# Inverse softmax denominators spread over the partitions by a DMA through DRAM, and one packed table of inputs, in a kernel on eight cores

## The chip, the cores and the metric

One Trainium2 chip, all 8 cores. Each core computes 8 of the 64 sequences; the cores don't talk to each other. The metric is the device time in microseconds of the slowest core, the median of several executions. Before the change the median of three is 196.16 us (195.16 to 196.51).

## What is computed

An audio tower of three parts on x (64 sequences of 256 rows of 64 channels), in float32:

```python
# 1: weights over a sliding window of 9 rows, 248 tokens are left
score = einsum('nwsu,u->nws', tanh(qry[:, :, None, :] + key + b), v)
h = einsum('nwsc,nws->nwc', x_win, softmax(score, axis=2))
# 2: attention with 8 heads of 64 channels on the layer norm of h
scores = einsum('bshc,bthc->bsth', q, k) * SCALE
A = softmax(scores, axis=2)
u = einsum('bsth,bthc->bshc', A, val).reshape(B, S, H * C)
h = h + u @ Wout + bout
# 3: eight experts 64 -> 256 -> 64, weighted by the softmax of the two best gates
h = h + sum over e of combine[e] * (relu(n2 @ W1[e].T + b1[e]) @ W2[e].T + b2[e])
```

## The kernel before

A core works on four pairs of sequences (p = 0 to 3), with one sequence (b = 0, 1) in each half of the partitions or in each half of the columns. It is a program of five instruction streams, one for each engine (TensorE, or PE; VectorE, or DVE; ScalarE, or ACT; GpSimd, or POOL; SyncE, or SP, which issues the DMAs). Every stream is a list of named stages written out by hand, such as `score(1, 7)` (pair 1, piece 7), and each stage waits for semaphores: `filled[step]` counts the PSUM results that TensorE has finished, `drained[step]` the ones that another engine has read out. `PE_ORDER` gives each TensorE stage its PSUM bank, and a stage first waits until the earlier users of its bank have been drained. A stream runs strictly in its order: whoever waits holds up all that stands behind it.

The stages of one pair, with the lines of the profile:

- Window weights: `keys_queries` (L1106), sums on DVE or POOL (L298), tanh on ACT (L519), `window_scores` (L1040), softmax, `window_spread` (L1071), `window_sum` (L1017).
- First layer norm: `h_rows` (L1080), squares, sums, `root` on POOL (L363), `norm1` (L677), transposes (L910).
- Attention: two `gram` (L952), eight `row_max` (L968, read by DVE at L736), two `maxima` (transposes at L904, a copy at L525, a small DMA at L323 of the negated maxima into a row of g), eight `score` (L940, exponentials at L412), four `attend_sum` (L1004), copied into `ut` by ACT (L420). `project` (L1028) multiplies with the output weights.
- Second norm, `gate`, eight `layer1` (L929, ACT at L396), four `layer2` (L992, ACT at L405), two `expert_rows` (transposes at L904), weighed by DVE (L711) and summed on POOL or, for the last pair, on DVE (L719 to L724). Then the store of the pair (L340).

The softmax's denominators: each `attend_sum` also yields the sum of the exponentials, in partitions 63 and 127 of `ut`, for 8 (b, head pair) columns of 248 tokens. SP's `denominators(p)` (L332) waits for all four copies and gathers these 2 x 8 rows into `den`, 16 partitions of 248. DVE's `invert(p)` takes the reciprocal (L688) and splits it by two subtractions (L691) into three parts that bfloat16 products carry exactly. TensorE's `inverses(p, b)` (L1127) spreads the 16 rows over 128 partitions: 8 products for each b, 16 a pair, 64 in all, with a 0-1 matrix `pick` as weights. DVE's `normalise(p, b)` (L700) multiplies the result in PSUM with `ut` into `utn` (128 partitions of 992), and `project(p)` reads `utn`.

The first loads: ACT's queue has the weights `kq_w`, the small `tok` and x transposed (`xt`) of pair 1; SP's has `xt` of pair 0, the constants in two pieces, the maps, the rest of `xt`, and the rows of x (`xin`). `keys_queries(p)` waits for its `xt`.

The source and the destination of the gather of denominators, for comparison with the change:

```python
sp.dma_start(den[:, :], ut[C - 1:128:C, p % 2, :, :, :])   # 16 x 248 <- 2 x 8 x 248
```

## Time and profile before

| | us |
|---|---|
| median of three runs | 196.16 |
| the profiled execution | 195.6 |
| its span on the slowest core (first to last instruction) | 193.8 |
| TensorE busy | 177.0 (91%) |
| DVE busy | 116.8 (60%) |
| ACT busy | 115.8 (60%) |
| POOL busy | 38.1 (20%) |
| time on the chain that ended last: PE | 79% |
| DMA on that chain | 4% |

The page of the profile sums the span up, and in further views the trace lists groups of instructions by line, the busy time of each engine in chosen stretches, who waited for whom, and the chain of work that ended last. In the last one each piece is released by the one ahead of it, so time taken from a piece can come off the span. A record of a product in float32 is half of it (two records for one product).

### The profile page before, as it was taken

To read this page: it belongs to the slowest core of one execution; us is meant where nothing else is said; L and a number is where in the kernel's file an instruction comes from. 1 tells how busy PE (TensorE), PEld (TensorE's weight loads), DVE (VectorE), ACT (ScalarE), POOL (GpSimd) and SP (SyncE) were. 2 spreads that over 40 slices of the span, in tenths; PEclk is the share of its full clock that TensorE was granted. 3 is DMA by queue.
4 is the path that set the end of the run, shared out by engine and by line. 5 is a ranking of instruction groups with operands and counts; after the bars stand their busy time and mean duration, and the time that the engine had idled before them with its cause. 6 is when DMAs were issued, how large, how long until landed. Compare 5 with 4: busy or idle time off the path is not lost.

```text
span 193.8 us, 3729 instructions; the slowest of 8 cores (192.0 to 193.8 us)
## 1 busy us (share of the span) xinstructions
PE 177.0 (91%) x1544; PEld 87.5 (45%) x1544; DVE 116.8 (60%) x189; ACT 115.8 (60%) x167; POOL 38.1 (20%) x54
## 2 busy tenths in 40 slices
PE   5398788889999999999999999999999999999950
PEld 2285664353434454553444444443454454364320
DVE  5564748985648987517796583024166848449183
ACT  3158647566859662878873528558591288568510
POOL 3006526600020002100000000206132019309200
PEclk9999999999999999999999999999999999999995
DMA  5992000000000000000000000000001000000000
...
DMA packets 3353, 4.57 MB, mean 24 GB/s; under 512 B 1048, under 2 KB 2568, under 8 KB 3336
## 3 DMA queue, kind: packets, MB, share of 16 engines
...
q10 hardware_dynamic: 432, 0.26, 0.5%
q8 instruction: 12, 0.20, 0.4%
q14 instruction: 5, 0.04, 0.1%
...
## 4 chain that ended last, share of the span: by engine, by line
PE 79%; DVE 4%; POOL 4%; DMA 4%; ACT 3%; issue 3%; ACTq 0%; DVEq 0%; POOLq 0%
PE psum L940 14%; PE psum L1004 14%; PE psum L992 13%; PE psum L929 13%; PE psum L904 4%; DMA xt<-in_xT 4%; PE psum L1028 4%; PE psum L968 3%; POOL tanh L298 3%; ACT tanh L519 2%; PE psum L1127 2%; PE psum L1106 2%; PE psum L952 2%; PE psum L1080 2%; PE psum L882 1%
## 5 line engine op out<-in xcount | busy, mean ns | idle before, releaser
L736 DVE TENSOR_REDUCE mx<-psum 128x4 f32<-128x992 f32 x32 | 36.8, 1185 | 9.1 <-PE psum L968 9.0
L412 ACT ACTIVATE prob<-psum 124x992 f32<-124x992 f32 x32 | 30.9, 997 | 8.2 <-PE psum L940 5.9
L396 ACT ACTIVATE hid<-psum 128x992 f32<-128x992 f32 x32 | 30.5, 997 | 3.8 <-PE psum L929 3.5
L940 PE MATMUL psum<-g,nst 64*124 64x496 f32 x128 | 30.6, 588 | 0.1
L929 PE MATMUL psum<-n2st,w1g 64*128 64x496 f32 x128 | 30.4, 590 | 0.0
L363 POOL TENSOR_TENSOR stat<-stat,power 124x4 f32<-124x4 f32 x8 | 8.1, 1012 | 111.6 <-DVE stat L670 111.6
L1004 PE MATMUL psum<-prob,nn 124*64 124x496 f32 x128 | 28.8, 584 | 0.0
L992 PE MATMUL psum<-hid,w 128*64 128x496 f32 x128 | 28.6, 583 | 0.0
L405 ACT ACTIVATE yt<-psum,biases 128x496 f32<-128x496 f32 x16 | 10.7, 675 | 19.5 <-PE psum L992 19.5
L711 DVE TENSOR_TENSOR yw<-psum,comb 124x1024 f32<-124x1024 f32 x8 | 9.7, 1223 | 13.6 <-PE psum L904 13.6
L420 ACT ACTIVATE ut<-psum 128x496 f32<-128x496 f32 x16 | 9.1, 580 | 12.2 <-PE psum L1004 12.2
L929 PEld LDWEIGHTS psum<-n2st,w1g 64*128 64x128 f32 x128 | 11.1, 187 | 9.4 <-issue 6.2
L992 PEld LDWEIGHTS psum<-hid,w 128*64 128x64 f32 x128 | 8.8, 136 | 13.8 <-issue 12.4
L940 PEld LDWEIGHTS psum<-g,nst 64*124 64x124 f32 x128 | 11.0, 183 | 8.7 <-issue 5.2
L1004 PEld LDWEIGHTS psum<-prob,nn 124*64 124x64 f32 x128 | 8.4, 136 | 14.0 <-issue 13.0
L298 POOL TENSOR_TENSOR tanh<-kq 128x261 f32<-128x261 f32 x18 | 11.0, 647 | 14.3 <-PE psum L1040 14.3
L968 PE MATMUL psum<-nst,g 64*128 64x248 bf16 x128 | 12.0, 271 | 1.1 <-DVE mx L736 0.5
L700 DVE TENSOR_TENSOR utn<-psum,ut 128x992 f32<-128x992 f32 x8 | 9.3, 1189 | 5.0 <-PE psum L1127 4.9
L968 PEld LDWEIGHTS psum<-nst,g 64*128 64x128 bf16 x128 | 5.3, 95 | 12.7 <-issue 6.7
L369 POOL TENSOR_TENSOR yw<-yw 124x512 f32<-124x512 f32 x6 | 8.0, 1329 | 15.3 <-DVE yw L711 15.2
L519 ACT ACTIVATE tanh<-tanh,tok 128x756 f32<-128x756 f32 (+1 forms) x6 | 9.2, 1554 | 1.2 <-POOL tanh L298 1.2
L1106 PE MATMUL psum<-xt,kq_w 128*128 128x256 f32 x16 | 7.0, 583 | 3.0 <-DMA xt<-in_xT 3.0
...
## 6 DMA issues: line engine op xcount, KB each, us to landing
...
out<-xt SPq DMA_DIRECT2D x4, 124.0 KB
...
```

The lines of the kernel that those rows point to most:

```text
L298: return engine.tensor_tensor(steps_of(to, [SKEWED + 1, n], [WIN, SPAN], [1, WIN]), steps_of(query, [1, n], [WIN, SPAN], [1, WIN]), steps_ ...
L396: nc.scalar.activation(hid[:, e, :, :], banks_of(f"l1_{e}", p)[:, :, 0:PAIR], ACT.Relu).then_inc(drained[f"l1_{e}"], 1)
L405: nc.scalar.activation(yt[:, ep, :], bank_of(f"l2_{ep}", p)[:, 0:PAIR], ACT.Identity, bias=b2[:, ep:ep + 1]).then_inc(drained[f"l2_{ep}"], 1)
L412: nc.scalar.activation(prob[0:HALF, prob_slot(p, i), :].rearrange("p (k n) -> p k n", k=2), banks_of(f"s{i}", p)[0:HALF, :, 0:PAIR], ACT.E ...
L519: nc.scalar.activation(of, of, ACT.Tanh, bias=tok[:, 1:2]).then_inc(tanh_done, 1)
L736: V.tensor_reduce(to[:, :, :, b], banks_of(f"mx{i}", p)[:, :, 0:PAIR].rearrange("p r (k s) -> p r k s", k=2), AX.X, ALU.max).then_inc(drai ...
L929: last = mm(banks_of(f"l1_{e}", p)[:, c, 0:PAIR], w1[rows, e, :], tokens(n2st[rows, p % 2]), start=True, stop=True)
L940: last = mm(banks_of(f"s{i}", p)[0:HALF, par, 0:PAIR], nst[rows, p % 2, b, tt, 0:HALF], g[rows, p % 2, four, :, b * TOKENS:(b + 1) * TOKEN ...
L968: last = mm(banks_of(f"mx{i}", p)[:, par, TOKENS * k:TOKENS * k + TOKENS], hi_half(g[rows, p % 2, four, k, at:at + 128]), keys, start=True ...
L992: last = mm(bank_of(f"l2_{ep}", p)[64 * par:64 * par + 64, 0:PAIR], w2[:, 2 * e + c, :], hid[:, e, c, :], start=(c == 0), stop=(c == 1))
L1004: last = mm(bank_of(f"av{i}", p)[64 * par:64 * par + 64, 0:PAIR], nn[0:HALF, p % 2, 2 * b + tt, 0:C], prob[0:HALF, prob_slot(p, 2 * i + tt ...
L1106: last = mm(bank_of("kq", p)[:, LENGTH * k:LENGTH * k + LENGTH], kq_w[:, k, :], xt[:, p, :], start=True, stop=True)
```

## The change

Four things change.

1. The spreading. After the reciprocal, which is no longer split, SP writes `rden` (16 x 248) to a DRAM tensor `inverses` (`keep_inverses`), waits for that write, and reads it back into `inv`, 128 partitions of 1984 elements (`spread_inverses`): 64 partitions get the first 8 rows, 64 the other 8. `normalise(p, b)` multiplies `ut` by `inv` in place, both in SBUF. The products of `inverses`, `pick` and `utn` are gone. `invert(p)` waits until the read of the pair before has landed, `spread_inverses(p)` until the pair before is normalised.
2. The inputs `kq_w`, `xt`, `tok`, the constants and the rows of x come as one DRAM tensor `table`, in five loads of whole columns. Load 0 (`kq_w`, `xt` of pair 0, `tok`, 516 columns) stands first on SP's queue, load 1 (`xt` of pair 1, `tmap`, `ident`, 512 columns) alone on ACT's.
3. `prob` has 8 slots instead of 6. The last pair's experts come in three groups, (0, 1), (2) and (3), so a third `expert_rows`, `weigh` and `expert_sum` follow. `keep_warm(1)` has 6 products instead of 4.
4. All streams are written in another order; POOL has `sums(3)` ahead of `root(0, 0)`.

```diff
-PROBS = 6
+PROBS = 8
...
+TABLE, LOADS = {}, [0]
+for _group in ((("kq_w", 4 * C), ("xt0", LENGTH), ("tok", 4)),
+               (("xt1", LENGTH), ("tmap", 2 * C), ("ident", 128)),
+               (("xt2", LENGTH), ("xt3", LENGTH)),
+               (("centre", C), ("spread", 256), ("band", 128), ("lower", 64), ("rankmax", 8),
+                ("x0", 4 * C)),
+               (("x1", 4 * C), ("x2", 4 * C), ("x3", 4 * C))):
...
-        utn = sb("utn", [128, 2, HP, TOKENS])
+        inv = sb("inv", [128, 2, HP, TOKENS])
...
+        def experts_of(p, pp):
+
+            return ((0, 1), (2,), (3,))[pp] if p == LAST else (2 * pp, 2 * pp + 1)
...
+        def load(eng, n):
+
+            cols = slice(LOADS[n], LOADS[n + 1])
+            eng.dma_start(table[:, cols], io["table"][:, cols]).then_inc(table_loaded[n], 16)
...
-            sp.dma_start(xt[:, 0, :], xt_v[:, 0, :]).then_inc(xt_loaded[0], 16)
-            sp.dma_start(const[:, 0:CONST_FIRST], io["const"][:, 0:CONST_FIRST]).then_inc(tmap_loaded, 16)
+            load(sp, 0)
             sp.dma_start(maps_in, io["maps"]).then_inc(maps_loaded, 16)
...
+            load(sp, 2)
+            load(sp, 3)
...
+            def keep_inverses(p):
+
+
+                hold(sp, inv_loaded, 16 * p)
+                hold(sp, den_inverted, p + 1)
+                sp.dma_start(io["inverses"], rden[0:2 * HEADS, :]).then_inc(inv_kept, 16)
+
+            def spread_inverses(p):
+
+
+                until_drained(sp, "maps", 0)
+                hold(sp, filled["products"], 1)
+                hold(sp, normalised, 2 * p)
+                hold(sp, inv_kept, 16 * (p + 1))
+                rows = io["inverses"]
+                sp.dma_start(inv[:, :, :, :].rearrange("p b h s -> p (b h s)"),
+                             bass.AP(rows.tensor, rows.offset, [[HEADS * TOKENS, 2], [0, C], [1, HEADS * TOKENS]])
+                             ).then_inc(inv_loaded, 16)
...
-            sums(2); root(0, 0); root(1, 0); sums(3); root(2, 0); root(0, 1); root(3, 0); root(1, 1); root(2, 1)
+            sums(2); sums(3); root(0, 0); root(1, 0); root(2, 0); root(0, 1); root(3, 0); root(1, 1); root(2, 1)
...
             def attn_sums(p, i):
 
-                until_drained(act, f"rb{i // 2}", p - 2)
+                until_filled(act, "op", p - 2)
...
             def invert(p):
 
-                if p >= 1:
-                    until_filled(dve, latest(p - 1, "rb0", "rb1"), p - 1)
+                hold(dve, inv_loaded, 16 * p)
                 dve.wait_ge(den_loaded[p % 2], 16 * (p // 2 + 1))
-                link(V.reciprocal(rden[0:16, :], den[:, :]))
-                for n in range(2):
-                    whole = rden[32 * n:32 * n + 16, :]
-                    ins = V.tensor_tensor(rden[32 * n + 32:32 * n + 48, :], whole, hi_half(whole), ALU.subtract)
-                    if n == 0:
-                        link(ins)
-                ins.then_inc(den_inverted, 1)
+                V.reciprocal(rden[0:16, :], den[:, :]).then_inc(den_inverted, 1)
 
             def normalise(p, b):
 
-                until_filled(dve, "op", p - 1)
-                dve.wait_ge(filled[f"rb{b}"], p + 1)
-                V.tensor_tensor(utn[:, b, :, :].rearrange("p (k r) s -> p k (r s)", k=2),
-                                banks_of(f"rb{b}", p)[:, :, 0:PAIR],
-                                ut[:, p % 2, b, :, :].rearrange("p (k r) s -> p k (r s)", k=2), ALU.mult
-                                ).then_inc(drained[f"rb{b}"], 1)
+                hold(dve, inv_loaded, 16 * (p + 1))
+                V.tensor_tensor(ut[:, p % 2, b, :, :], ut[:, p % 2, b, :, :], inv[:, b, :, :], ALU.mult
+                                ).then_inc(normalised, 1)
...
             def project(p):
 
                 free("op", p)
-                for b in range(2):
-                    until_drained(pe, f"rb{b}", p)
+                hold(pe, normalised, 2 * (p + 1))
```

The change shows in the order of three streams. SP's queue first, in the middle of the program, from the gather of pair 0's denominators on. Before (L332 is the gather, L323 the copy of maxima into g):

```order
L332 DMA den<-ut 16x1x248 [waits drained_av2,drained_av3,drained_av1,drained_av0]
L323 DMA g<-mneg 2x4x248 [waits drained_mt1]
L323 DMA g<-mneg 2x4x248 [waits drained_mt0]
L332 DMA den<-ut 16x1x248 [waits drained_av2,drained_av1,drained_av3,drained_av0,den_inverted]
L323 DMA g<-mneg 2x4x248 [waits drained_mt1]
```

and in the changed kernel (L337 is the gather, L344 the write to DRAM, L354 the read, L328 the maxima):

```order
L337 DMA den<-ut 16x1x248 [waits drained_av2,drained_av3,drained_av1,drained_av0]
L344 DMA inverses<-rden 16x248 [waits den_inverted]
L328 DMA g<-mneg 2x4x248 [waits drained_mt0]
L354 DMA inv<-inverses 128x1x1984 [waits inv_kept,filled_products,drained_maps]
L328 DMA g<-mneg 2x4x248 [waits drained_mt0]
L337 DMA den<-ut 16x1x248 [waits drained_av2,drained_av3,drained_av1,drained_av0]
```

Two DMAs of the chain, the write and the read, stand on the queue behind a wait for DVE, and one copy of maxima (of pair 1) between them.

TensorE's stream around `project(0)`. In the kernel before, the products of `inverses(0, 1)` and `inverses(0, 0)` come well ahead of it:

```order
L1127 MATMUL psum<-rden,pick 64x248 [waits den_inverted,pick_ready,drained_s0]
L1127 MATMUL psum<-rden,pick 64x248 x7
L1127 MATMUL psum<-rden,pick 64x248 [waits drained_mt1,drained_et]
L1127 MATMUL psum<-rden,pick 64x248 x7
L1071 MATMUL psum<-wt,const 64x128 [waits drained_mx2]
L1071 MATMUL psum<-wt,const 64x128 x7
L1004 MATMUL psum<-prob,nn 64x496 x4
```

In the changed kernel `project(0)` (L1038) stands right behind an `attend_sum` of pair 1 (L1014), and the window sum of pair 3 (L1028), maxima (L914) and the centring of h2 (L1090) follow:

```order
L1014 MATMUL psum<-prob,nn 64x496 [waits drained_s5]
L1014 MATMUL psum<-prob,nn 64x496 x3
L1038 MATMUL psum<-ut,o_w 64x248 [waits normalised]
L1038 MATMUL psum<-ut,o_w 64x248 x7
L1028 MATMUL psum<-band,table 64x128 [waits drained_s0]
L1028 MATMUL psum<-band,table 64x128 x3
L914 MATMUL psum<-table,mx 32x128 [waits drained_mx3,drained_mx0]
```

The wait of `project` is now for DVE's two multiplications (`normalised`), and the stages that TensorE has between the last `attend_sum` of a pair and its `project` are other ones, pair by pair: for pair 0 the list below shows them in the source's words.

```python
attend_sum(0, 2); row_max(1, 3); score(1, 3); norm1_cols(2); score(1, 7); window_weights(3); score(1, 2)
gram(2, 1); gram(2, 0); maxima(1, 0); window_spread(3); attend_sum(1, 1); row_max(2, 2); score(1, 6)
row_max(2, 1); score(1, 4); score(1, 1); row_max(2, 6); score(1, 5); score(1, 0); row_max(2, 0); row_max(2, 3)
attend_sum(1, 3); project(0)
# pair 1, from its last attend_sum
attend_sum(1, 2); norm2_cols(0); score(2, 5); row_max(2, 4); score(2, 4); norm1_cols(3); score(2, 0)
row_max(2, 5); score(2, 1); gram(3, 0); maxima(2, 1); layer1(0, 7); layer1(0, 1); layer1(0, 5); layer1(0, 4)
gate(0); gram(3, 1); row_max(3, 3); score(2, 6); row_max(3, 1); score(2, 2); row_max(3, 2); layer1(0, 2)
row_max(3, 7); layer1(0, 3); row_max(3, 0); layer1(0, 6); row_max(3, 5); score(2, 3); row_max(3, 4)
score(2, 7); row_max(3, 6); attend_sum(2, 0); attend_sum(2, 1); layer2(0, 3); maxima(3, 1); maxima(3, 0)
attend_sum(2, 3); attend_sum(2, 2); layer2(0, 2); project(1); h2_rows(0); score(3, 1); layer1(0, 0)
# pair 2 goes on from its last attend_sum, in the line above
h2_rows(1); h2_centred(1); score(3, 4); score(3, 5); score(3, 2); score(3, 0); score(3, 3)
norm2_cols(1); score(3, 6); score(3, 7); attend_sum(3, 2); layer2(0, 1); attend_sum(3, 1); project(2)
layer2(0, 0); attend_sum(3, 3); attend_sum(3, 0); h2_centred(2); layer1(1, 5); expert_rows(0, 0)
# pair 3 goes on from attend_sum(3, 0)
layer1(1, 3); layer1(1, 0); layer1(1, 2); norm2_cols(2); gate(1); layer1(1, 7); layer1(1, 1)
expert_rows(0, 1); layer1(2, 7); layer1(1, 4); layer1(1, 6); layer1(2, 3); layer2(1, 1); layer2(1, 2)
layer2(1, 0); layer2(1, 3); project(3)
```

DVE's stream around the reading of pair 3's last `row_max`. Before (L736 reads a `row_max`, L700 is `normalise(1, 1)` and `normalise(1, 0)`, L688 and L691 are `invert`):

```order
L688 RECIPROCAL rden<-den 16x248 [waits den_loaded1,filled_rb0]
L691 TENSOR_TENSOR rden<-rden 16x248 [waits dve_step] x2
L736 TENSOR_REDUCE mx<-psum 128x4 [waits filled_mx4]
L700 TENSOR_TENSOR utn<-psum,ut 128x992 [waits filled_rb1,filled_op]
L700 TENSOR_TENSOR utn<-psum,ut 128x992 [waits filled_rb0]
L688 RECIPROCAL rden<-den 16x248 [waits den_loaded0,filled_rb0]
```

and in the changed kernel (L708 is `normalise(1, 0)` and `normalise(1, 1)`, L746 reads `row_max(3, 6)`, L803 is `residual(1)`, L703 `invert(2)`):

```order
L708 TENSOR_TENSOR ut<-ut,inv 128x992 [waits inv_loaded]
L746 TENSOR_REDUCE mx<-psum 128x4 [waits filled_mx6]
L708 TENSOR_TENSOR ut<-ut,inv 128x992
L803 SCALAR_TENSOR_TENSOR h2t<-psum,biases,ht 128x248 [waits filled_op,filled_h2n]
L703 RECIPROCAL rden<-den 16x248 [waits den_loaded0]
```

The reading of `row_max(3, 6)` now stands behind a multiplication that waits for the read from DRAM, and `invert(2)` behind `residual(1)`.

## Rows read from the trace of the kernel before

**Rows 1.** The page: busy us (share of the span) and number of instructions.

```profile
PE 177.0 (91%) x1544; PEld 87.5 (45%) x1544; DVE 116.8 (60%) x189; ACT 115.8 (60%) x167; POOL 38.1 (20%) x54
```

**Rows 2.** Busy us by stretch: length, PE, PEld, DVE, ACT, POOL, clock, DMA share, GB/s.

```profile
5.00:10.00 5.00, 2.04 (x5) 1.14 (x5) 2.75 (x3) 0.60 (x1) 0.00 (x0) 1.00 0.97 260
35.00:40.00 5.00, 3.85 (x52) 1.69 (x50) 5.00 (x6) 3.68 (x4) 2.29 (x4) 1.00 0.00 0
40.00:50.00 10.00, 9.88 (x127) 4.64 (x121) 7.18 (x8) 6.19 (x10) 0.00 (x0) 1.00 0.02 4
140.00:150.00 10.00, 9.72 (x76) 4.63 (x74) 5.80 (x6) 6.11 (x9) 2.77 (x3) 1.00 0.05 15
```

**Rows 3.** The chain that ended last: shares of 193.8 us by line; one piece.

```profile
by line: PE psum L940 14.3%; PE psum L1004 14.3%; PE psum L992 13.2%; PE psum L929 13.1%; PE psum L904 3.7%; DMA xt<-in_xT 3.7%; PE psum L1028 3.5%; PE psum L968 3.3%; POOL tanh L298 2.8%; issue 2.8%; ACT tanh L519 2.2%; PE psum L1127 2.2%;
...
78.25 0.25 PE psum L910 x8
```

**Rows 4.** The same chain at the start: start us, us, what, records.

```profile
1.67 7.09 DMA xt<-in_xT
...
8.80 2.08 PE psum L1106 x4
10.88 2.56 PE psum L882 x12
13.44 1.56 PE psum L1106 x4
```

**Rows 5.** Instructions in order of time, TensorE's at the start.

```profile
3.83 2.02 PE L1106 MATMUL psum<-xt,kq_w 128*128 128x256 f32 x4
...
16.24 1.13 PE L1106 MATMUL psum<-xt,kq_w 128*128 128x256 f32 x4
...
22.25 1.16 PE L894 MATMUL psum<-utn 128*128 128x128 f32 x8
```

**Rows 6.** The chain at the end of the span.

```profile
187.72 1.24 DVE yw L711
```

**Rows 7.** Groups by line: shapes, count, busy us, mean ns, idle before.

```profile
L700 DVE TENSOR_TENSOR utn<-psum,ut 128x992 f32<-128x992 f32 x8 | 9.3, 1189 | 5.0 <-PE psum L1127 4.9
L420 ACT ACTIVATE ut<-psum 128x496 f32<-128x496 f32 x16 | 9.1, 580 | 12.2 <-PE psum L1004 12.2
```

**Rows 8.** Order of time: SP's gather for pair 2, and DVE waiting for it.

```profile
109.25 0.54 SPq L332 DMA_DIRECT2D den<-ut  x1
...
111.20 1.69 DVE L688 RECIPROCAL rden<-den 16x248 f32<-16x248 f32 x1 [1.46 <-DMA den<-ut]
```

**Rows 9.** SP's waits: us, times, longest.

```profile
SPq L114 <- DMA out<-xt: 2.5, 1, 2.5
```

**Rows 10.** Stretches: pair 0's gather in slices of 0.1 us, a store, loads.

```profile
60.50:60.60 0.10, 0.10 (x6) 0.10 (x4) 0.00 (x0) 0.10 (x1) 0.00 (x0) 1.00 0.12 40
60.70:60.80 0.10, 0.10 (x2) 0.01 (x2) 0.08 (x1) 0.10 (x1) 0.00 (x0) 1.00 0.14 50
60.80:60.90 0.10, 0.10 (x2) 0.00 (x0) 0.10 (x1) 0.10 (x1) 0.00 (x0) 1.00 0.10 30
168.60:169.10 0.50, 0.50 (x6) 0.23 (x4) 0.00 (x0) 0.48 (x1) 0.00 (x0) 1.00 0.26 92
12.00:13.00 1.00, 1.00 (x6) 1.00 (x6) 1.00 (x1) 0.33 (x1) 0.00 (x0) 1.00 0.98 374
```

**Rows 11.** The page's DMA issues: count, KB of each.

```profile
out<-xt SPq DMA_DIRECT2D x4, 124.0 KB
...
den<-ut SPq DMA_DIRECT2D x4, 15.5 KB
```

**Rows 12.** Stretches at the end; the granted clock is the third number from the right.

```profile
187.00:188.00 1.00, 0.59 (x16) 0.45 (x15) 0.50 (x2) 0.00 (x0) 0.00 (x0) 1.00 0.00 0
188.00:189.00 1.00, 0.00 (x0) 0.00 (x0) 0.97 (x2) 0.00 (x0) 0.00 (x0) 0.90 0.00 0
189.00:190.00 1.00, 0.00 (x0) 0.00 (x0) 0.97 (x2) 0.00 (x0) 0.00 (x0) 0.50 0.00 0
```

More of the change, by code:

```diff
@@ L853, in _ @@
-            row_max(2, 3); norm2(0); row_max(2, 7); variance1(3); row_max(2, 4); norm1(3); gate_scores(0)
-            row_max(2, 5); gate_ranks(0); row_max(3, 3); row_max(3, 2); row_max(3, 6); row_max(3, 0); row_max(3, 1)
-            row_max(3, 7); row_max(3, 5); invert(1); row_max(3, 4); normalise(1, 1); normalise(1, 0); invert(2)
-            gate_weights(0); residual(1); normalise(2, 0); normalise(2, 1); variance2(1); residual(2); norm2(1)
-            weigh(0, 0); variance2(2); norm2(2); gate_scores(1); weigh(0, 1); invert(3); normalise(3, 0)
@@ L858, in _ @@
[L858 to L860 removed]
+            norm1(0); softmax_shift(2); set_up_products(); variance1(1); softmax_norm(2); norm1(1); row_max(0, 0)
+            row_max(0, 3); row_max(0, 1); row_max(0, 2); band_weights(2); row_max(0, 7); row_max(0, 6)
@@ new lines, in _ @@
+            row_max(3, 3); row_max(3, 1); row_max(3, 2); row_max(3, 7); row_max(3, 0); row_max(3, 5); row_max(3, 4)
+            gate_ranks(0); normalise(1, 0); row_max(3, 6); normalise(1, 1); residual(1); invert(2); variance2(1)
+            norm2(1); gate_weights(0); normalise(2, 0); normalise(2, 1); residual(2); variance2(2); weigh(0, 0)
+            norm2(2); invert(3); gate_scores(1); weigh(0, 1); gate_ranks(1); gate_weights(1); normalise(3, 0)
+            normalise(3, 1); residual(3); weigh(1, 0); gate_scores(2); variance2(3); gate_ranks(2); norm2(3)
@@ L1182, in _ @@
-            row_max(2, 0); score(1, 7); score(1, 3); score(1, 6); row_max(2, 6); project(0); window_sum(3)
-            row_max(2, 1); row_max(2, 3); h2_centred(0); attend_sum(1, 2); attend_sum(1, 3); maxima(2, 0)
-            h2_rows(0); norm2_cols(0); row_max(2, 7); score(1, 2); h_rows(3); layer1(0, 0); row_max(2, 4)
-            attend_sum(1, 1); layer1(0, 1); score(2, 1); layer1(0, 7); norm1_cols(3); score(2, 0); gate(0)
-            score(2, 5); row_max(2, 5); gram(3, 0); score(2, 4); gram(3, 1); maxima(2, 1); attend_sum(2, 0)
@@ L1187, in _ @@
-            row_max(3, 3); layer1(0, 3); row_max(3, 2); layer1(0, 2); row_max(3, 6); score(2, 2); row_max(3, 0)
-            layer1(0, 5); row_max(3, 1); score(2, 3); row_max(3, 7); score(2, 6); row_max(3, 5); layer1(0, 4)
-            score(2, 7); row_max(3, 4); attend_sum(2, 2); attend_sum(2, 3); maxima(3, 0); maxima(3, 1)
-            inverses(1, 1); attend_sum(2, 1); inverses(1, 0); layer2(0, 0); project(1); layer2(0, 2); layer2(0, 1)
-            inverses(2, 0); inverses(2, 1); score(3, 1); score(3, 5); score(3, 0); score(3, 2); score(3, 3)
@@ L1192, in _ @@
-            h2_rows(1); score(3, 6); h2_centred(1); score(3, 7); attend_sum(3, 0); project(2); attend_sum(3, 1)
-            attend_sum(3, 3); h2_centred(2); norm2_cols(1); expert_rows(0, 0); layer1(0, 6); score(3, 4)
-            layer1(1, 0); layer1(1, 3); layer2(0, 3); attend_sum(3, 2); norm2_cols(2); gate(1); layer1(1, 5)
-            layer1(1, 7); layer1(1, 2); layer1(1, 4); expert_rows(0, 1); layer1(1, 1); layer1(1, 6); layer1(2, 3)
-            h2_rows(2); layer2(1, 0); inverses(3, 0); layer2(1, 3); inverses(3, 1); layer2(1, 2); project(3)
@@ new lines, in _ @@
+            row_max(1, 7); score(0, 6); row_max(1, 0); score(0, 7); score(0, 2); h_rows(2); row_max(1, 2)
+            maxima(1, 1); attend_sum(0, 3); attend_sum(0, 1); attend_sum(0, 2); row_max(1, 3); score(1, 3)
+            norm1_cols(2); score(1, 7); window_weights(3); score(1, 2); gram(2, 1); gram(2, 0); maxima(1, 0)
+            window_spread(3); attend_sum(1, 1); row_max(2, 2); score(1, 6); row_max(2, 1); score(1, 4); score(1, 1)
+            row_max(2, 6); score(1, 5); score(1, 0); row_max(2, 0); row_max(2, 3); attend_sum(1, 3); project(0)
```

270 lines of the change are left out of this document (127 added, 143 removed), and 62 rows, old and new, of tables (BANKS, PE_ORDER).

## The prediction

> **What bounds the kernel now.** I read the page's busy times first, then the busy time by stretches of the span, then the chain that ended last by line. TensorE is busy 177.0 of 193.8 us [rows 1]. The stretches show where it is not: 2.96 us idle between 5 and 10 us, 1.15 between 35 and 40, 0.12 from 40 to 50 and 0.28 from 140 to 150, and the end [rows 2]. From 40 us to the last products nothing but TensorE's own order counts, so one microsecond of products removed there is worth one, and one microsecond for which it waits costs one. The chain by line gives the price of a stage: each row's share times 193.8 us, divided by the stages it holds [rows 3]. score (L940) 14.3%, 27.7 us over 32 = 0.87 us; attend_sum (L1004) 27.7 over 16 = 1.73; layer2 (L992) 25.6 over 16 = 1.60; layer1 (L929) 25.4 over 32 = 0.79; row_max (L968) 6.4 over 32 = 0.20; project (L1028) 6.8 over 4 = 1.70; the inverses (L1127) 2.2%, 4.3 us over 4 pairs. A gram has a score's columns, 0.87. The small transposes and 64-column stages I take at 0.25 [rows 3], expert_rows at 0.5.
>
> **What is removed.** The 64 products of L1127, **-4.3 us**. DVE loses two subtractions a pair, 1.0 us; it isn't the bound.
>
> **The start.** The second keys_queries waits for xT's second pair, which is issued at 1.67 us and takes 7.09 [rows 4]; the first starts at 3.83 [rows 5]. After the change one load brings the weights and pair 0, and one, first on ACT's queue, brings pair 1: together 0.53 MB, where 0.38 MB were issued first. The 0.15 MB more take 0.6 us at the 260 GB/s of [rows 2], so the first products start near 4.4 and the second ones right behind them, near 6.5 instead of 8.80. The first pair's sums, 0.6 us late, then hold DVE, and of the 2.3 us I let **-1.5 us** reach the window scores. GpSimd's sums(3) now stand ahead of the roots, which takes some of the 1.15 us idle before 40 away: **-0.3**. Bounds for both together: 0 and -3. At the tail the last weigh (1.24 us [rows 6]) and its sums become half as long, but three groups queue on DVE instead of two, behind a gate_ranks that comes later: **-0.3**, bounds +0.3 and -1.1. PROBS at 8 and two more warm products lie under waits that are there anyway: 0.
>
> **The new chain of a pair.** From the last attend_sum to project: ut is copied (0.58 [rows 7], with its wait 0.65), den is gathered, inverted, written to DRAM, read back into 128 partitions, and multiplied into ut twice.
> - den's DMA: issued at 109.25, the waiting reciprocal starts at 111.20 [rows 8]: 1.95 us. The reciprocal takes 1.69.
> - The write to DRAM of 16 rows: nearest rows, the same 1.95 us for 16 rows between SBUF, and 2.5 us of SP's wait for a whole store [rows 9]. I take 2.0.
> - The read. It writes 128 x 1984 x 4 bytes = 1.016 MB, and the price hangs on how many of the 16 DMA engines carry it. Its source pattern is 2 rows, each repeated 64 times, of 1984 elements; its leading size is 2. den's gather has the same form (source 2 x 8 x 248, destination 16 rows), and its 15.5 KB move in four slices of 0.1 us at a share of 0.10 to 0.14 and 30 to 50 GB/s [rows 10, 11]: 2 of 16 engines (0.125), 20 GB/s each. The store has 124 rows on both sides and runs at 0.26 and 92 GB/s: 4 of 16, 23 each. Loads with 128 rows on both sides run at 0.98 and 374 GB/s, 23.4 each [rows 10]. Two engines is 2 for (2, 16), 4 for (124, 124) and 16 for (128, 128): the largest number up to 16 that divides both leading sizes. For (2, 128) that is 2. At 22.5 GB/s each, 1.016 MB take 22.6 us; den's 1.95 less 0.4 of moving leave 1.55 fixed. **24.2 us**; at 20 GB/s 27.0, at 24 GB/s 22.7. If all 16 carried it, at 350 GB/s, it would be 4.5.
> - Two multiplications of 992 columns from SBUF: 1.19 us each with PSUM [rows 7], taken the same: 2.4.
>
> [...]
>
> **What covers it.** TensorE runs in order, and project(p) waits for both multiplications. What stands between, by the order of the change and the prices above:
> - Pair 0: 8 score, 6 row_max, 2 gram, 2 attend_sum, 4 small: 6.96 + 1.2 + 1.74 + 3.46 + 1.0 = 14.4 us. Needed: 0.65 + 1.95 + 1.7 + 2.0 + 24.2 + 2.4 = 32.9. Stall **18.5**.
> - Pair 1: DVE inverts only after row_max(2, 5), which fills 3.5 us on and is read by 4.7. Behind normalise(1, 0), which waits for the read, DVE has row_max(3, 6), and TensorE's maxima(3, 1) waits for that one; so the stall comes ahead of project. 4.7 + 1.7 + 2.0 + 24.2 + 1.2 + 1.2 = 35.0 against 8 score, 10 row_max, 7 layer1, 2 gram, 2 attend_sum, 1 layer2, 4 small = 22.3. Stall **12.7**.
> - Pair 2: invert stands behind residual(1), so starts at 1.6 + 1.7 + 0.5 = 3.8: 3.8 + 1.7 + 2.0 + 24.2 + 2.4 = 34.1 against 2 layer2, 1 project, 8 score, 1 layer1, 2 attend_sum, 4 small = 17.1. Stall **17.0**.
> - Pair 3: invert stands behind norm2(2), 3.8 again: 34.1 against 10 layer1, 2 expert_rows, 4 layer2, 3 small = 16.05. Stall **18.0**.
>
> Together **+66.2 us**. SP's queue adds nothing of its own: maxima(1, 0) now stands behind the write of pair 0, but its reader comes after that write has been issued.
>
> **The clock.** [...] What coming back costs the start shows in durations, though the clock recorded there reads 1.00: after the wait of 2.96 us the same four L1106 records take 2.08, later 1.56, against 1.13 at 16.24, and the twelve of L882 2.56 where eight of that shape in L894 take 1.16, so 1.74 for twelve [rows 4, 5]. That is 0.95 + 0.82 + 0.43 = 2.2 us a restart, and in all four the slow products come before the next pair's last attend_sum, so no stall swallows them: **+8.8** (0 if no restart is slow, 12 if each loses 3).
>
> **The sum.** The profiled execution took 195.6 us, span 193.8; the median of the runs is 196.16, within their scatter. 195.6 - 4.3 - 1.5 - 0.3 - 0.3 + 66.2 + 8.8 = 264.2: **264 us**.
>
> **The rivals.**
> - *All 16 engines carry the read.* For it: the destination has 128 rows, as the loads that run at 374 GB/s. Against it: den's destination has 16 rows and yet two engines moved it. The need falls to 13.2 us for pair 0 and about 14.4 for pairs 2 and 3, under covers of 14.4, 17.1 and 16.05: no stall. 195.6 - 6.4 = **189 us**. This is the case on the other side, and it decides at about 5.5 us of read: beyond that pair 0 stalls, beyond 6 to 7 pairs 3 and 2 too.
> - *Something between*, 4 or 8 engines because the pattern reaches the queue in another form. With 4 the read takes 12.8 us and the stalls are 7.1, 1.3, 5.6 and 6.6, with some of the clock's cost: about **215 us**. Nothing in the rows speaks for it.
> - *Two engines, but restarts cost nothing:* 264.2 - 8.8 = **255 us**. It lies inside the range.
>
> **How the numbers follow.** Two engines 0.87, 16 engines 0.09, between 0.04. Low end: 24 GB/s an engine (-6), no cost of the clock (-9), the start at its best (-1.5): 247. High end: 20 GB/s (+11), the write at 2.75 (+3), restarts at 3 us (+3): 281. Leaving out 13 in 100, and a little of the first case at its ends, the range is 247 to 281. A difference of 1% is about what a measurement of this kernel can tell from none. Faster by over 1% is the second case, 0.09; within 1% 0.01; slower 0.90.
>
> **What would show it.** Right: four stretches in which TensorE is idle for 12 to 19 us, with a DMA share near 0.13 and 40 to 48 GB/s, three ending at project and one at maxima(3, 1); DVE's multiplications waiting for the DMA; a clock of 0.50 in the stalls. Wrong: a share near 1 for 3 us a pair, with no idle TensorE after 40 us. The start is right if the second keys_queries begins near 6.5 us.

## The result, and the profile after

The changed kernel takes **261.22 us**, median of five runs (259.69 to 262.99), against 195.94 for the kernel before in the same measurement: a ratio of 1.327, 95% interval 1.320 to 1.334. The ratio goes by the two of the five runs in which neither die was slower than the other, so it is a little below 261.22 over 195.94. The prediction was 264, range 247 to 281. The profiled execution took 259.69 us, its span 257.9.

The page of the changed kernel: busy us (share of the span) and instructions, the granted clock in 40 slices of 6.4 us, and one row of the groups (shapes, count, busy us, mean ns, idle before).

```profile
PE 197.8 (77%) x1482; PEld 94.4 (37%) x1482; DVE 115.0 (45%) x183; ACT 116.3 (45%) x166; POOL 38.3 (15%) x54
...
PEclk9995699999995569999759888558888657888886
...
L708 DVE TENSOR_TENSOR ut<-ut,inv 128x992 f32<-128x992 f32 x8 | 9.3, 1189 | 59.9 <-DMA inv<-inverses 59.9
```

Against [rows 1] TensorE has 62 instructions fewer and is busy 20.8 us more. Its idle time went from 16.8 to 60.1 us. 20.8 + 43.3 are the 64.1 us by which the span grew, so the loss has two parts that are to be explained apart: waiting, and work that became slower. DVE's two multiplications a pair (1189 ns each, as in [rows 7]) waited 59.9 us for the read.

TensorE's waits (us in total, times, longest), and, in order of time, the product groups that waited (start, us, what, in brackets the idle time ahead):

```profile
PE psum L1038 <- DVE ut L708: 37.7, 3, 16.1
PE psum L914 <- DVE mx L746: 9.2, 1, 9.2
```

```profile
89.24 3.57 PE L1038 MATMUL psum<-ut,o_w 128*64 128x248 f32 x16 [16.05 <-DVE ut L708]
...
131.88 1.03 PE L914 MATMUL psum<-table,mx 128*32 128x128 f32 x4 [9.19 <-DVE mx L746]
...
169.43 3.58 PE L1038 MATMUL psum<-ut,o_w 128*64 128x248 f32 x16 [11.15 <-DVE ut L708]
...
210.98 3.42 PE L1038 MATMUL psum<-ut,o_w 128*64 128x248 f32 x16 [10.52 <-DVE ut L708]
```

Four waits: three end at project (pairs 0, 2, 3), one at maxima(3, 1). What they wait for stands in the chain of the first one (start, us, what):

```profile
65.12 21.75 DMA inv<-inverses
86.87 0.02 issue
86.89 2.31 DVE ut L708 x2
89.20 0.04 issue
89.24 3.15 PE psum L1038 x13
```

Stretches of the same trace, columns as in [rows 2] (the last three numbers are the granted clock, the share of the 16 DMA engines and GB/s). The first two lie in the first wait, the other three far behind it:

```profile
75.00:80.00 5.00, 0.00 (x0) 0.00 (x0) 0.00 (x0) 0.00 (x0) 0.00 (x0) 0.75 0.12 52
80.00:85.00 5.00, 0.00 (x0) 0.00 (x0) 0.00 (x0) 0.00 (x0) 0.00 (x0) 0.50 0.13 54
...
140.00:150.00 10.00, 10.00 (x66) 5.05 (x64) 3.86 (x8) 7.59 (x12) 1.01 (x1) 0.81 0.06 20
180.00:190.00 10.00, 10.00 (x82) 5.26 (x80) 6.30 (x10) 7.27 (x10) 4.29 (x5) 0.81 0.05 14
230.00:240.00 10.00, 10.00 (x74) 4.73 (x71) 2.98 (x5) 6.17 (x8) 2.73 (x3) 0.81 0.01 2
```

Share 0.125 with all other engines idle is 2 of 16 DMA engines, at 52 to 54 GB/s 26 to 27 each. The clock falls to 0.50 in the wait, the level of [rows 12] at 189 to 190 us, where TensorE has no work either. It reads 0.81 from about 138 us on, in places where TensorE doesn't wait at all. That I had not expected, and the runs below deal with it. Six of the eight cores show it, and cores 4 and 5 of the same execution don't. This is core 5 at 140 to 150 us:

```profile
140.00:150.00 10.00, 10.00 (x76) 4.93 (x74) 3.85 (x8) 8.03 (x13) 1.01 (x1) 1.00 0.04 9
```

### The profile page after: what moved, and what is told of

The parts are those of the page before. It is cut to its first block, busy times and chain, and to the rows that moved or that the text cites. A ratio compares the mean times of both kernels' runs of the same rounds, so it can differ in the third digit from the quotient of the medians.

```text
span 257.9 us, 3595 instructions; the slowest of 8 cores (246.7 to 257.9 us)
## 1 busy us (share of the span) xinstructions
PE 197.8 (77%) x1482; PEld 94.4 (37%) x1482; DVE 115.0 (45%) x183; ACT 116.3 (45%) x166; POOL 38.3 (15%) x54
## 4 chain that ended last, share of the span: by engine, by line
PE 46%; DMA 37%; DVE 8%; ACT 5%; issue 2%; SPq 0%; ACTq 0%; DVEq 0%
DMA inv<-inverses 34%; PE psum L1002 8%; PE psum L1014 7%; PE psum L939 6%; PE psum L1038 5%; PE psum L950 4%; PE psum L914 3%; DVE ut L708 3%; PE psum L1116 2%; PE psum L1050 2%; DMA table<-in_table 2%; DMA inverses<-rden 2%; PE psum L978 2%; ACT tanh L544 2%; PE psum L1090 2%
## 5 line engine op out<-in xcount | busy, mean ns | idle before, releaser
L1038 PE MATMUL psum<-ut,o_w 128*64 128x248 f32 x64 | 12.8, 572 | 37.7 <-DVE ut L708 37.7
L746 DVE TENSOR_REDUCE mx<-psum 128x4 f32<-128x992 f32 x32 | 36.4, 1184 | 5.3 <-PE psum L978 4.7
L708 DVE TENSOR_TENSOR ut<-ut,inv 128x992 f32<-128x992 f32 x8 | 9.3, 1189 | 59.9 <-DMA inv<-inverses 59.9
L939 PE MATMUL psum<-n2st,w1g 64*128 64x496 f32 x128 | 34.6, 671 | 0.0
L1002 PE MATMUL psum<-hid,w 128*64 128x496 f32 x128 | 33.6, 675 | 0.0
L950 PE MATMUL psum<-g,nst 64*124 64x496 f32 x128 | 32.7, 616 | 0.0
L1014 PE MATMUL psum<-prob,nn 124*64 124x496 f32 x128 | 31.5, 633 | 0.0
L1038 PEld LDWEIGHTS psum<-ut,o_w 128*64 128x64 f32 x64 | 6.4, 206 | 45.0 <-DVE ut L708 40.6
L719 DVE TENSOR_TENSOR yw<-psum,comb 124x1024 f32<-124x1024 f32 (+1 forms) x9 | 10.0, 1106 | 18.5 <-PE psum L914 18.5
L939 PEld LDWEIGHTS psum<-n2st,w1g 64*128 64x128 f32 x128 | 12.7, 212 | 11.8 <-issue 9.4
L1014 PEld LDWEIGHTS psum<-prob,nn 124*64 124x64 f32 x128 | 9.1, 147 | 17.3 <-issue 16.3
L305 POOL TENSOR_TENSOR tanh<-kq 128x261 f32<-128x261 f32 x18 | 11.3, 661 | 10.6 <-PE psum L1050 10.6
L914 PE MATMUL psum<-table,mx 128*32 128x128 f32 x16 | 3.6, 329 | 9.2 <-DVE mx L746 9.2
```

The lines of the kernel that those rows point to most:

```text
L305: return engine.tensor_tensor(steps_of(to, [SKEWED + 1, n], [WIN, SPAN], [1, WIN]), steps_of(query, [1, n], [WIN, SPAN], [1, WIN]), steps_ ...
L708: V.tensor_tensor(ut[:, p % 2, b, :, :], ut[:, p % 2, b, :, :], inv[:, b, :, :], ALU.mult).then_inc(normalised, 1)
L746: V.tensor_reduce(to[:, :, :, b], banks_of(f"mx{i}", p)[:, :, 0:PAIR].rearrange("p r (k s) -> p r k s", k=2), AX.X, ALU.max).then_inc(drai ...
L914: return nc.tensor.transpose(out, of, ident[rows, rows])
L939: last = mm(banks_of(f"l1_{e}", p)[:, c, 0:PAIR], w1[rows, e, :], tokens(n2st[rows, p % 2]), start=True, stop=True)
L950: last = mm(banks_of(f"s{i}", p)[0:HALF, par, 0:PAIR], nst[rows, p % 2, b, tt, 0:HALF], g[rows, p % 2, four, :, b * TOKENS:(b + 1) * TOKEN ...
```

## The experiments

The edits are shown shortened: a line can be a part of its line in the source, and `...` stands for code left out.

**The engine count.** e1, e2 and e3 read `inv` in two DMAs of 64 partitions each, whose leading number L is 64, 4 or 2 (for 64 the middle pair is left out), and the waits on `inv_loaded` count 32 a pair instead of 16:

```diff
-sp.dma_start(inv[...], bass.AP(rows.tensor, rows.offset, [[HEADS * TOKENS, 2], [0, C], [1, HEADS * TOKENS]]))
+for half in range(2):
+    sp.dma_start(inv[C * half:C * half + C, ...], bass.AP(rows.tensor, rows.offset + half * HEADS * TOKENS,
+                 [[0, L], [0, C // L], [1, HEADS * TOKENS]]))
```

> The read of the inverses is split into two DMAs of 64 partitions each, whose source pattern has 64 as its leading size and not 2; nothing else changes. Theory (few engines): the read took 21.6 to 22.2 us in the changed kernel because its leading size of 2 gave it 2 of 16 DMA engines (DMA share 0.12 to 0.13, 52 to 54 GB/s). With 64 it gets all 16: about 3 us of moving and 1.5 fixed, so 4.5 to 5.5 us, no wait of TensorE at project, no clock below 1.00 after 40 us, and a time of 189 to 192 us. Rival (source or destination): the read is slow because each of two rows of DRAM is read 64 times, or because rows of 7.9 KB are slow to write; then the split changes nothing and the time is 258 to 263 us.

> The same two DMAs, but each source pattern leads with a size of 4 (4 x 16 repeats of the row). Theory (few engines): both halves go over the same 4 engines at 27 GB/s each, DMA share 0.25, 108 GB/s, 9.4 us of moving and about 11 us in all; TensorE waits some 4 us for pair 0, nothing for pair 1, and 3 to 4 us for pairs 2 and 3; 200 to 212 us with what the clock costs. Rival (source or destination): the form of the repeats doesn't matter, and the time is that of the run with 64 as the leading size.

> The same two DMAs, each source pattern leading with a size of 2 (2 x 32 repeats). Theory (few engines): 2 engines again, the read takes 20 to 22 us and the time is that of the changed kernel, 258 to 263 us. Rival (two DMAs instead of one are what helps): the time falls as with 64.

e1: **194.19 us**, ratio 0.993 (0.990 to 0.996). e2: 238.73, ratio 1.220 (1.210 to 1.229). e3: 279.53, ratio 1.428 (1.423 to 1.433). One stretch inside a read of each, e1, e2, e3 in turn:

```profile
67.00:70.00 3.00, 3.00 (x22) 1.39 (x20) 2.29 (x3) 2.31 (x4) 0.00 (x0) 1.00 1.05 243
```

```profile
75.00:80.00 5.00, 0.00 (x0) 0.00 (x0) 0.00 (x0) 0.00 (x0) 0.00 (x0) 0.77 0.25 67
```

```profile
75.00:80.00 5.00, 0.00 (x0) 0.00 (x0) 0.00 (x0) 0.00 (x0) 0.00 (x0) 0.82 0.13 32
...
84.00:90.00 6.00, 0.00 (x0) 0.00 (x0) 0.00 (x0) 0.00 (x0) 0.00 (x0) 0.50 0.13 52
```

Shares of 1.05, 0.25 and 0.13 are 16, 4 and 2 engines: the leading number sets the count, and the destination of 64 partitions doesn't. That is the step on which the prediction stood. With 16 engines the loss is gone; TensorE then waits once for normalise, 1.3 us, and the time is still 2 us above the 189 to 192 that I expected. But the rates are off: 15 GB/s an engine in e1, 17 in e2, and 16 in the first half of e3's read against 26 near its end, where the changed kernel has 27 throughout. So the reads took 7.0, 17 to 18 and 27 to 28 us, and e2 and e3 came out slower than expected (200 to 212 and 258 to 263).

**Why an engine moves less in these forms.** Three causes were possible: engines that read the same DRAM row at once, two DMAs in flight on the same engines, or the pattern as such. e6 is the changed kernel with one number altered, so that both engines read the first row (both halves then get the same inverses); e11 is e3 with a wait of SP between its two DMAs.

```diff
-[[HEADS * TOKENS, 2], [0, C], [1, HEADS * TOKENS]]
+[[0, 2], [0, C], [1, HEADS * TOKENS]]
```

```diff
 for half in range(2):
+    hold(sp, inv_loaded, 32 * p + 16 * half)
     sp.dma_start(inv[C * half:C * half + C, ...
```

> The changed kernel with one number altered: the read's leading step is 0 and not 7936 elements, so the one DMA still has 2 lines of 64 rows for 128 partitions, but both come from the first DRAM row (heads of the second half then get the inverses of the first, the output is not the reference's). Asked is why the read in two DMAs of 2 lines each took 28 us and this one takes 22. If two DMA engines that read the same DRAM row at the same time get in each other's way, each falls from 27 GB/s to some 16 to 20, the read takes 28 to 35 us and the time is 275 to 300 us. If it was that two DMAs were in flight on the same engines, the read stays at 22 us and the time at 259 to 263.

> The version with the read in two DMAs of 2 lines each, on 2 engines (279.5 us, a read 28 us long), with SyncE waiting for the first DMA to land before it issues the second. Theory: two DMAs in flight on the same engines slow each other down (14 to 20 GB/s an engine in the first part of the read, 27 GB/s at its end, and 27 GB/s where one DMA reads one row for all). Then each alone takes 508 KB over 54 GB/s, 9.4 us, and 1.6 us fixed, the two 21 to 23 us, and the time is 257 to 265 us. Rival: the slow rate is the cost of this pattern (leading 2, then 32, in a destination of 64 partitions); then the two take 30 us or more and the time is 285 to 292.

e6, in the same stretch as above, and e11, first in its first DMA and then in its second:

```profile
80.00:85.00 5.00, 0.00 (x0) 0.00 (x0) 0.00 (x0) 0.00 (x0) 0.00 (x0) 0.50 0.13 51
```

```profile
75.00:80.00 5.00, 0.00 (x0) 0.00 (x0) 0.00 (x0) 0.00 (x0) 0.00 (x0) 0.90 0.13 35
...
90.00:100.00 10.00, 0.00 (x0) 0.00 (x0) 0.00 (x0) 0.00 (x0) 0.00 (x0) 0.50 0.13 31
```

e6 took 254.15 us (5 less than expected, since no stretch at 0.81 showed), with a read as fast as before, so a shared source row is not it. e11 took 312.5, the median of four from 310.75 to 322.98: each DMA alone runs at 31 to 35 GB/s on two engines, so two in flight are not it either, and my expectation (257 to 265) was wrong. What is left of the three is the pattern as such, and in it the destination: in e11 each DMA fills one half of the partitions with its two engines, in the changed kernel and in e6 the one DMA fills both halves, at 51 to 54 GB/s. Whether the place of the destinations is the cause I did not try by itself. Which engine writes which partitions no run shows, nor why e3 is faster near its end (52 GB/s from 84 us on, 32 between 75 and 80).

**One DMA on 16 engines.** e12 writes each row of inverses 8 times to DRAM, by two small DMAs, and reads with a leading number of 16; it has the edits of e8 (below) too.

```diff
-sp.dma_start(io["inverses"], rden[0:2 * HEADS, :]).then_inc(inv_kept, 16)
+rows, n = io["inverses"], HEADS * TOKENS
+for half in range(2):
+    sp.dma_start(bass.AP(rows.tensor, rows.offset + 8 * n * half, [[TOKENS, HEADS], [n, 8], [1, TOKENS]]),
+                 rden[HEADS * half:HEADS * half + HEADS, :] ... broadcast 8 times).then_inc(inv_kept, 16)
...
-[[HEADS * TOKENS, 2], [0, C], [1, HEADS * TOKENS]]
+[[HEADS * TOKENS, 16], [0, 8], [1, HEADS * TOKENS]]
```

> One DMA on 16 engines: two small DMAs write each row of inverses 8 times to DRAM (64 lines of 992 bytes each, 16 rows in all), and the read is one DMA whose leading number is 16, each line of it 8 partitions. With the 8 more products at the start and row_max(3, 6) ahead of normalise(1, 0), so that it is to be compared with 191.2 us, where two DMAs at a time took 7.0 us. If two DMAs in flight are what slows the engines, this one moves 1016 KB at up to 16 times 27 GB/s: 2.4 us and 1.6 fixed, a read of 4 to 5 us; the write gets 0.2 to 1 us longer; the wait of TensorE for normalise (2.6 us) goes down to 0 to 1 and the time to 189 to 191. Rival: 250 GB/s is the limit of this read however it is issued; then it stays at 6 to 7 us and the time at 191 to 192.5.

```profile
67.00:70.00 3.00, 3.00 (x23) 1.16 (x20) 0.97 (x1) 2.43 (x3) 0.00 (x0) 1.00 1.06 246
```

194.98 us, ratio 0.995 (0.992 to 0.998), where e8 has 0.974. The read runs at 246 GB/s (243 in e1) and takes 6.9 us, and the write became longer: 3.2 us from its issue to that of the read, against 2.2 in e8. TensorE waits 4.3 us instead of 2.6. For the other pairs the write is 3.2 to 3.3 us against 1.5 to 1.9. On the rate the rival was right: some 245 GB/s is what this read gets on 16 engines in either form. On the time it was not: it gave 191 to 192.5, and the longer waits are only 1.7 of the 3.8 us by which e12 lies above e8. The rest I did not trace.

The rows of 128 on both sides that moved at 374 GB/s [rows 10] also had 16 engines and all partitions, and e12 reads 16 separate rows of DRAM. So the number of engines alone does not hold the read at 245, and a DRAM row shared by all of them doesn't either.

**How much was the clock?** e5 fills the waits of the changed kernel with products of zeros, at project 0, 2, 3 and maxima(3, 1):

```diff
+def fill(step, p, products):
+    free(step, p)
+    for _ in range(products):
+        mm(bank_of(step, p)[:, 0:496], hi_half(idle[:, 0:128]), idle[:, :].bitcast(BF16), start=True, stop=True)
...
-attend_sum(1, 3); project(0)
+attend_sum(1, 3); fill("op", 0, 70); project(0)
```

> The changed kernel with products of zeros (bf16, 128 columns by 496, 70, 40, 46 and 42 of them) ahead of project(0), maxima(3, 1), project(2) and project(3), in the bank that the step fills anyway: TensorE works where it stood idle 16.1, 9.2, 11.2 and 10.5 us. At some 0.21 us each they fill 14.5, 8.3, 9.5 and 8.7 us, less than each wait. The read, the tables and the order stay. My theory: of the 65 us lost, the waits take 43 net and the slower clock behind them the rest (TensorE busy 197.8 us where 172.7 is due), of which a part lies in stretches that the read covers and is free. So the clock stays near 1.00, the real products of TensorE fall back to about 173 us, the waits, fillers counted as waiting, grow to 60 to 70, and the time falls to 240 to 250 us. Rival one: the low level (0.81) late in the kernel comes from how much TensorE works and not from its pauses; then it stays or gets worse and the time is 260 us or more. Rival two: all of the slow stretches lie under the read; then the time stays at 259 to 262.

e9 is the changed kernel again, in a later group of runs and on another chip than e5 and e6.

> The changed kernel itself once more, as the yardstick of this group. The kernel with one row repeated, which has the same waits and the same read, took 254 us on another chip and had no stretch at a granted clock of 0.81; the kernel with row_max(3, 6) put first took 249 us without one. If the stretch at 0.81 belongs to the changed kernel, it is in this run again and the time is 259 to 263. If it belongs to the chip or the hour, the time is 253 to 256 here and the waits are the same to 1 us.

e9 took **254.86 us**, ratio 1.301 (1.294 to 1.308). Its page, two stretches, and its four waits:

```profile
PE 184.0 (73%) x1482; PEld 89.8 (36%) x1482; DVE 115.1 (46%) x183; ACT 115.0 (46%) x166; POOL 38.3 (15%) x54
```

```profile
90.00:95.00 5.00, 4.93 (x28) 2.78 (x30) 2.69 (x4) 0.38 (x1) 0.00 (x0) 0.50 0.00 0
...
180.00:190.00 10.00, 10.00 (x90) 5.17 (x88) 8.21 (x11) 7.49 (x10) 6.05 (x7) 1.00 0.05 15
```

```profile
90.07 3.58 PE L1038 MATMUL psum<-ut,o_w 128*64 128x248 f32 x16 [16.38 <-DVE ut L708]
...
132.44 1.03 PE L914 MATMUL psum<-table,mx 128*32 128x128 f32 x4 [8.99 <-DVE mx L746]
...
170.00 3.58 PE L1038 MATMUL psum<-ut,o_w 128*64 128x248 f32 x16 [14.48 <-DVE ut L708]
...
210.60 3.57 PE L1038 MATMUL psum<-ut,o_w 128*64 128x248 f32 x16 [14.30 <-DVE ut L708]
```

The same kernel, the same read, the same places, and no 0.81: the clock is 0.50 for 4 to 5 us behind a wait and 1.00 from there on. TensorE is busy 184.0 instead of 197.8 us, and the waits are 54.2 instead of 46.9, since where TensorE is slow it has less left to wait for. Core 5 of the result, one of the two without 0.81, gives the same two numbers: busy 184.0 us, waits 54.2. So the stretch at 0.81 is not bound to this kernel's work. It costs some 5 us of the result: the ratios 1.327 and 1.301 lie 5.1 us apart, and core 0 took 257.9 us where core 5 took 253.3. What brings it stays open. The kernel before, in the same group of runs as the result, had a mean clock of 0.98 to 0.99 on every core.

e5 took 250.32 us, ratio 1.281 (1.272 to 1.290), just above the 240 to 250 that I expected, and against e6, whose waits are those of the changed kernel, on the same chip (254.15) it is 3.8 us faster. TensorE's groups by line:

```profile
L891 PE MATMUL psum<-idle 128*128 128x496 bf16 x198 | 42.1, 373 | 0.0
...
L1047 PE MATMUL psum<-ut,o_w 128*64 128x248 f32 x64 | 12.3, 554 | 11.2 <-DVE ut L710 11.2
```

The fillers and the waits together are 53.3 us, against 52.6 in e6, and the real products take 222.0 - 42.1 = 179.9 us against 184.3. In the fillers the clock was 1.00, but behind the 2 to 5 us still idle after them it fell again on this core, to 0.50 to 0.56 in the next 3 us, and three of the four projects are about as slow as before (3.3 to 3.6 us against 1.8). The two cores also differ at the start: e6's has the slow stretch at 20 to 28 us that the next section deals with, e5's doesn't, and no filler stands there. So cores of a kind have to be compared. With that stretch e5's core 4 took 246.5 us, and e6's cores 0, 5 and 7 took 249.8 to 251.1; without it e5's seven others took 243.7 in the mean, and e6's cores 1, 4 and 6 took 246.4. The clock behind the waits that the fillers gave back is thus worth 3 to 4 us. What it cost behind the idle time left after them stayed in.

**The start.** e7 is e1 with 8 more products of zeros between window_scores(1) and window_weights(0):

```diff
-window_scores(1); window_weights(0)
+window_scores(1); keep_warm(2, 8); window_weights(0)
```

> The version with the read on 16 engines (194.2 us), with 8 more products of zeros right after window_scores(1), ahead of window_weights(0), where TensorE stands idle 1.5 us at 17.5 us and the granted clock is 0.50 from 19.3 to 28 us. They take about 1.7 us. My theory: the start of the changed kernel gains its 1.8 us, and loses them again to the clock after that pause; with the pause filled the clock stays at 1.00, the 8 us at half clock cost nothing any more, and the time is 190.5 to 192.5. Rival: the clock falls because of how little TensorE worked over the whole stretch ahead of it (1.4 of 2, 0.5 of 1), or what waits there is DVE's softmax and not TensorE; then the time is 193.5 to 195.

192.09 us, ratio 0.980 (0.978 to 0.983). e1's stretches at the start, then e7's:

```profile
18.00:20.00 2.00, 0.72 (x7) 0.48 (x9) 1.10 (x4) 0.38 (x1) 2.00 (x5) 0.91 0.01 4
20.00:24.00 4.00, 4.00 (x24) 3.81 (x24) 2.54 (x7) 2.35 (x2) 4.00 (x7) 0.50 0.02 4
24.00:28.00 4.00, 4.00 (x57) 3.18 (x60) 0.74 (x2) 1.14 (x3) 1.09 (x3) 0.50 0.00 0
```

```profile
18.00:20.00 2.00, 2.00 (x15) 0.92 (x12) 1.19 (x3) 0.22 (x1) 2.00 (x4) 1.00 0.02 6
20.00:24.00 4.00, 3.35 (x36) 2.67 (x34) 3.16 (x8) 3.06 (x4) 4.00 (x8) 1.00 0.01 4
24.00:28.00 4.00, 3.22 (x101) 2.60 (x101) 2.05 (x6) 1.29 (x5) 2.28 (x4) 1.00 0.00 0
```

Core 0 of the changed kernel has the same hole, 1.5 us up to 18.2, and in both the clock is at half for some 10 us behind it, from before 20 us to beyond 29. But the hole alone doesn't bring that. Core 7 of the changed kernel has the same wait at the same time, and its clock holds:

```profile
18.21 0.39 PE L1066 MATMUL psum<-table,sn 63*96 63x63 f32 x4 [1.50 <-DVE sn L772]
```

```profile
20.00:24.00 4.00, 3.52 (x58) 3.00 (x61) 2.48 (x7) 2.89 (x4) 4.00 (x7) 1.00 0.01 4
```

Between 18 and 30 us of that execution the clock falls on cores 0, 1, 3, 4 and 5 (means of 0.50 to 0.79 from 20 to 24 us) and holds at 1.00 on 2, 6 and 7. With the hole filled it reads 1.00 from 18 to 32 us on all eight cores, in e7 and in e8 and e12, which have the same products. On the slowest core the score products that began at 41.7 us before, 41.8 after and 42.4 in e1 begin at 39.8.

**DVE's order.** e4, and e10 beside e9 on one chip, are the changed kernel with one swap on DVE; e8 is e7 with the same swap.

```diff
-normalise(1, 0); row_max(3, 6); normalise(1, 1)
+row_max(3, 6); normalise(1, 0); normalise(1, 1)
```

> The changed kernel with one DVE stage moved: row_max(3, 6) is read ahead of normalise(1, 0), not behind it. Theory (head of DVE's line): TensorE's wait of 9.2 us at maxima(3, 1) goes, and a wait of about 4 us appears at project(1), since 5.3 us of attend_sum and layer2 now run under the read: 4 to 6 us less, 255 to 257 us. Rival (the read sets the end anyway): project(1) waits for the same landing, the stage moved saves only its own 1.2 us, 259 to 261 us.

> The kernel with row_max(3, 6) ahead of normalise(1, 0) on DVE again, beside the changed kernel on one chip. Its total waits were the same as those of the changed kernel (47.0 against 46.9 us), since what maxima(3, 1) no longer waits is waited at project(1), so by the waits it should be even: 0 to 2 us faster. If it is 4 us faster or more in the same hour, the order of DVE itself is worth that, most likely because the second read then ends over work of TensorE that would otherwise run after it.

> The same (16 engines, 8 more products at the start) with row_max(3, 6) ahead of normalise(1, 0) on DVE: the row maximum that maxima(3, 1) needs no longer stands behind a wait for the second read. In the version on 16 engines TensorE waited only 1.3 us, for normalise, so theory and rival differ little: 0 to 1 us less than the run before it, 190 to 192.5; more than 1 us would mean that DVE's order holds back more than that one wait.

e4 took 248.63 us, ratio 1.265 (1.259 to 1.271), 6 to 8 less than expected, but with nothing beside it on its chip to compare with; e10 took 248.56, ratio 1.267 (1.261 to 1.274), against e9's 254.86: 6.3 us for one swap, where I expected 0 to 2. The waits of TensorE in e10:

```profile
88.50 3.58 PE L1038 MATMUL psum<-ut,o_w 128*64 128x248 f32 x16 [16.14 <-DVE ut L708]
...
130.66 3.47 PE L1038 MATMUL psum<-ut,o_w 128*64 128x248 f32 x16 [3.13 <-DVE ut L708]
...
162.57 3.57 PE L1038 MATMUL psum<-ut,o_w 128*64 128x248 f32 x16 [14.50 <-DVE ut L708]
...
203.86 3.58 PE L1038 MATMUL psum<-ut,o_w 128*64 128x248 f32 x16 [13.94 <-DVE ut L708]
```

The 9.0 us at maxima(3, 1) became 3.1 at project(1), and the others stayed: 47.7 us instead of 54.2. Between the two places stand the attend_sums of pair 2. In e9 they run behind the wait, in e10 under the read, and the third read is issued at 138.49 us instead of 145.54. I had compared e4's total of waits (47.0) with that of the result (46.9) and had read them as equal, though the second was short because TensorE's clock was low.

e8 took **191.19 us**, ratio 0.974 (0.970 to 0.979), the fastest version: 0.9 us less than e7, with intervals that overlap a little.

## Why the prediction was right, and where it was not

**The read on two engines: right.** Share 0.12 to 0.13 in the four waits; e1, e2 and e3 show the count follow the leading number. The number that the prediction worked out from [rows 10], the largest up to 16 that divides both leading sizes, agrees with the shares of all five forms: 0.13, 0.25 and 1.05 for 2, 4 and 64 over 64 partitions (e3, e2, e1), 0.12 to 0.13 and 1.06 for 2 and 16 over 128 (the changed kernel, e12).

**The read's length: 2 us too long.** The step was 22.5 GB/s an engine and 24.2 us; it landed after 21.75, at 27 GB/s an engine. The runs e1, e2 and e11 lie far below that, at 15 to 17.5 (243 GB/s on 16 engines, 67 on 4, 31 to 35 on 2). The fixed part was too small, which hid some of the error in the rate: pair 0's read is issued at 65.12 us and its bytes begin to move at about 67.5, 2.4 us later, where the step had 1.55 for all that is fixed.

```profile
67.00:67.50 0.50, 0.50 (x8) 0.40 (x6) 0.50 (x1) 0.30 (x1) 0.00 (x0) 1.00 0.00 0
67.50:68.00 0.50, 0.50 (x4) 0.18 (x2) 0.50 (x2) 0.50 (x1) 0.00 (x0) 1.00 0.15 63
```

The write took 1.4 us, not 2.0. These two are 2.6 to 2.8 us a pair, some 11 of the 12 us by which the waits were over-sized against e9.

**SP's queue: put at nothing, 0.7 us for pair 0.** The copy of maxima(1, 0) stands between pair 0's write and its read, and waits for ACT until 64.45 us. The write has landed by then, at about 64.3, and the read goes out only behind the copy:

```profile
62.91 0.35 SPq L344 DMA_DIRECT2D inverses<-rden  x1
64.47 0.53 SPq L328 DMA_DIRECT2D g<-mneg  x1
65.12 0.51 SPq L354 DMA_DIRECT2D inv<-inverses  x1
```

From the write's issue to the read's it is 2.2 us here and 1.5 in the other pairs. The step looked at who reads the maxima, and not at what the copy itself waits for.

**The four places: right.** Pair 1's wait comes ahead of project, at maxima(3, 1), behind row_max(3, 6). Predicted 18.5, 12.7, 17.0 and 18.0, together 66.2; e9 has 16.4, 9.0, 14.5 and 14.3, together 54.2. In the profiled result they are 46.9, because its covers ran at 0.81.

**The clock: right in size behind the waits, under-sized for the result.** Due were 177.0 - 4.3 = 172.7 us of products; e9 has 184.0, 11.3 more, the result 197.8, 25.1 more. The term was +8.8 for four restarts. On e9's five cores whose clock held at the start TensorE is busy 179.3 to 181.8 us, 7 to 9 more than is due, so the restarts were priced about right. What failed is that the term counted restarts behind waits alone: a stretch at half the clock at the start, 4 to 5 us of busy time on the other three cores, was not in it, and 0.81 from 138 us on was nothing that a row of before showed. The two errors have opposite signs, and 264 came nearer to 261 than its terms were to theirs: that is luck. With e9's clock the kernel takes 255.

**The start: the mechanism right, the gain wrong.** The step was -1.5 and -0.3. The first products begin at 5.13 us (predicted 4.4) and the second ones follow right behind, as in this group of eight records of the changed kernel:

```profile
5.13 3.78 PE L1116 MATMUL psum<-table 128*128 128x256 f32 x8 [1.09 <-DMA table<-in_table]
```

That puts the second ones near 7.0, later than the predicted 6.5 and earlier than the 8.80 of before. But the scores of core 0 begin at 41.8 us, no earlier than before (39.7 to 41.7 over its cores). On cores 2, 6 and 7, where the clock holds, they begin at 37.9 to 39.5. So the gain reached the scores, and the clock took it back on the cores that set the time. On the slowest core it is there in e7, 1.9 us. The earlier products end in a hole of 1.5 us ahead of window_weights(0), which waits for DVE's softmax.

**The tail: right in sign.** From the last product to the end of DVE's last sum it is 3.0 us before and 2.5 after; the term was -0.3.

**The removed products: not priced by themselves.** No run put them back. e8 and e7 are 4.8 and 3.9 us below the kernel before; the sum of the same terms without a stall is -6.4, and e7 still waits 2.6 us.

**The rivals.** All 16 engines in the changed kernel did not happen, but e1 shows what it would be: 194.2 and not 189, for the read takes 7.0 us instead of 4.5, beyond the point of 5.5 us from which pair 0 waits, and the start gives nothing on the slowest core. The case of 4 engines gave 239 in e2 and not 215: its read took 17 to 18 us and not 12.8. The third, 255 without restarts, names e9's time (254.9) and not its mechanism: there the restarts are paid, and the waits are 12 us shorter than the sum had them.
